# A two-layer graph network kernel: turns written out, the next layer norm moved to the front of a turn, GpSimd work moved behind masking and F, scores summed by thirds over all tiles

### What is the reference?

```python
def gnn0(x, adj, W1, b1, W2, b2, W3, b3, W4, b4):      # both masks are adj
    q, k = x @ W1.T + b1, x @ W2.T + b2
    att = jnp.einsum('bnd,bmd->bnm', q, k) / 28.0
    dia_att = softmax(where(adj == 0, NEG, att))
    prior_att = softmax(where(adj == 0, NEG, 6.0 * adj))
    fusion_att = softmax(where(adj == 0, NEG, dia_att * prior_att))     # F
    g_x1 = fusion_att @ x @ W3.T + b3
    no_self_att = softmax(where(adj == 1, NEG, att))                    # A
    return g_x1 + no_self_att @ g_x1 @ W4.T + b4

def gnn1(hs, adj, rels, E, ...):                       # rels is adj too
    ctx  = (adj @ (hs @ Wadj.T + badj)) / deg_c + (adj.T @ (hs @ Wrev.T + brev)) / rdeg_c
    ctx += hs @ Wself.T + bself
    rel  = einsum('bij,bijr->bir', adj, E[rels]) @ Wr.T + br * deg      # and the same reversed
    return ctx + rel

h = relu(layernorm(x)); x = x + gnn0(h, adj, ...)
h = relu(layernorm(x)); x = x + gnn1(h, adj, ...)
```

### What does the change do?

The loop is written out as 16 turns. In each turn VectorE makes the sums for the layer norm of turn m where it made the masks of turn n, and the masks and degrees of n right before their scores; it makes F (`fusion`) one result step earlier for tile 0, and A (`off_edge_weights`) ahead of all results. ScalarE makes the norm of m before and between its first steps of `norm1`. GpSimd makes the low halves of m after a wait for the masked scores, and adds the bias for the next turn after a wait for F. The load of x is issued one turn earlier in the queue's order. `att_job` sums over the thirds of the features outermost, and waits for each third of `tT` by itself.

```diff
-        def turns(eng, body, last):
-            body(Turn(0, 0))
-            body(Turn(0, 1))
-            with eng.Fori(1, ST // 2 - 1) as it:
-                body(Turn(it, 0))
-                body(Turn(it, 1))
-            body(Turn(ST // 2 - 1, 0))
-            last(Turn(ST // 2 - 1, 1))
+        def turns(body):
+            for k in range(ST):
+                body(Turn(0, k))
...
 # sync: def turn(t)
-                if more2:
-                    sp.wait_ge(g_xb, t.count(4, 4))
-                    load(t.plus(2))
...
                 for i in range(TILES):
+                    if i == 2 and not is_last(t, 3):
+                        sp.wait_ge(g_xb, t.plus(1).count(4, 4))
+                        load(t.plus(3))
                     wait(sp, v_out, t.count(4, i + 1))
...
 # gpsimd: def turn(t)
-                x1_free(t)
-                for i in range(TILES):
-                    add_bias(t, i)
                 if more:
                     hT_arrived(t.plus(1))
                     for c in range(C):
                         join_hT(c)
+                if more2:
+                    norm0(t.plus(2))
                 for i in range(TILES):
                     rstd_of(t, (v_ve, t.count(4, i + 1)), g_rstd, 1, slice(i, i + 1))
                 if more2:
-                    norm0(t.plus(2))
+                    pool.wait_ge(v_a, t.plus(1).count(3, 3))
                     low_h(t.plus(2))
+                if more:
+                    pool.wait_ge(v_Fn, t.plus(1).count(1, 1))
+                    x1_free(t.plus(1))
+                    for i in range(TILES):
+                        add_bias(t.plus(1), i)
...
 # scalar: def turn(t)
+                if more2:
+                    norm0(t.plus(2), 0)
+                    norm0(t.plus(2), 1)
                 norm1(t, 0)
+                if more2:
+                    high_h(t.plus(2), 0)
                 norm1(t, 1)
+                if more2:
+                    high_h(t.plus(2), 1)
...
                     exp_scores(n)
-                if more2:
-                    norm0(t.plus(2), 0)
-                    norm0(t.plus(2), 1)
                 if more:
                     exp_fusion(n)
-                if more2:
-                    high_h(t.plus(2), 0)
-                    high_h(t.plus(2), 1)
...
 # vector: def turn(t)
-                if more:
-                    masks(n)
+                if more2:
+                    norm0_stats(m)
...
+                if more2:
+                    norm0_shift(m)
                 residual0(t, 0)
...
                 norm1_shift(t, 2)
-                if more:
-                    degrees(n)
...
-                if more2:
-                    norm0_stats(m)
-                if more:
+                if more:
+                    masks(n)
+                    degrees(n)
                     shift_scores(n)
-                if more2:
-                    norm0_shift(m)
                 for q in range(4):
                     split_agg(t, 1, q)
                 if more:
                     edge_rows(n)
                     mean_scales(n)
                     weights(n)
+                    off_edge_weights(n)
                 result_self(t, 0)
+                if more:
+                    fusion(n)
                 result_adj(t, 0)
-                if more:
-                    off_edge_weights(n)
                 result_rev(t, 0)
-                if more:
-                    fusion(n)
...
 # tensor: def att_job(t)
-                pe.wait_ge(s_tT, t.count(3, 3))
                 pe.wait_ge(g_hT, t.count(3, 3))
-                for i in range(TILES):
-                    for c in range(C):
+                for c in range(C):
+                    pe.wait_ge(s_tT, t.count(3, c + 1))
+                    for i in range(TILES):
                         for g in range(2):
                             rows = slice(i * P + g * N, i * P + (g + 1) * N)
                             last = nc.tensor.matmul(ps(B_ATT)[graph(g), i * N:(i + 1) * N], tT[:, c, rows], hT[:, c, rows],
-                                                    start=(c == 0), stop=(c == C - 1))
+                                                    start=(c == 0 and i == 0),
+                                                    stop=(c == C - 1 and i == TILES - 1))
```

More of the change, by code:

```diff
@@ L457, in _ @@
             transpose(hTp, hn[:, 1], slice(0, TILES), hT_in)
-            turns(sp, turn, turn)
+            sp.wait_ge(g_xb, 4)
+            load(Turn(0, 2))
+            turns(turn)
             for par in range(2):
@@ L522, in turn @@
                 more, more2 = not is_last(t, 1), not is_last(t, 2)
-                if isinstance(t.it, int) and t.index == 0:
-                    pool.wait_ge(s_bias, 1)
-                x1_free(t)
-                for i in range(TILES):
-                    add_bias(t, i)
                 if more:
@@ L545, in _ @@
             low_h(Turn(0, 0))
-            turns(pool, turn, turn)
+            pool.wait_ge(s_bias, 1)
+            x1_free(Turn(0, 0))
+            for i in range(TILES):
+                add_bias(Turn(0, 0), i)
+            turns(turn)
         @block.scalar
@@ L728, in _ @@
             copy_af(first)
-            turns(act, turn, turn)
+            turns(turn)
         @block.vector
@@ L1015, in turn @@
                     weights(n)
+                    off_edge_weights(n)
                 result_self(t, 0)
-                result_adj(t, 0)
-                if more:
-                    off_edge_weights(n)
-                result_rev(t, 0)
                 if more:
                     fusion(n)
+                result_adj(t, 0)
+                result_rev(t, 0)
                 result(t, 1)
@@ L1092, in _ @@
             largest(2)
-            turns(dve, turn, turn)
+            turns(turn)
         @block.tensor
@@ L1356, in _ @@
             transpose_largest(2, 6)
-            turns(pe, turn, turn)
+            turns(turn)
 def kernel(**inputs):
```

### What did one profiled run look like?

How to read it: one execution, slowest core, us unless ns; L and a number is a source line. 1 busy time by engine, 2 the same in 40 slices (tenths; PEclk the granted TensorE clock), 3 DMA queues, 4 the chain that set the end, 5 groups by cost and what they waited for, 6 DMA issues and landing times.

```text
span 780.8 us, 17479 instructions
## 1 busy us (share of the span) xinstructions
PE 741.1 (95%) x6461; PEld 455.3 (58%) x6461; DVE 621.2 (80%) x1524; ACT 365.1 (47%) x645; POOL 254.5 (33%) x269
## 2 busy tenths in 40 slices
PE   8887999999999999999999999999999999999888
PEld 5454655656566565655656555665656556565545
DVE  6887969788696978879697886969788796978654
ACT  5654446364444536444454644455464445544230
POOL 2331422416142331615233151523316152333010
PEclk9989999999999999999999999999999999999989
DMA  9613223435232343423134342322434332232121
GB/s 321 177 42 75 51 80 75 130 75 126 53 84 71 74 128 74 128 58 92 53 72 128 74 128 58 92 66 61 126 74 128 70 81 63 62 88 43 41 41 40
DMA packets 123758, 68.31 MB, mean 87 GB/s; under 512 B 99408, under 2 KB 120400, under 8 KB 123728
## 3 DMA queue, kind: packets, MB, share of 16 engines
q1 hardware_dynamic: 123728, 67.91, 34.5%
HBM read 30.93 MB, written 12.58 MB: 56 GB/s over the span
## 4 chain that ended last, share of the span: by engine, by line
PE 60%; DVE 27%; issue 8%; ACT 3%; POOL 1%; DMA 1%; DVEq 1%; POOLq 0%; ACTq 0%
PE bank L1104 46%; PE bank L1177 5%; PE bank L1200 4%; DVE st L737 4%; DVE yz_lo L902 3%; DVE Fn L858 2%; DVE An L843 2%; PE bank L1215 2%; DVE a L820 1%; DVE amax L822 1%; PE bank L1150 1%; DVE a L816 1%; ACT h2n L604 1%; DVE x L891 1%; DVE esum L830 1%
## 5 line engine op out<-in xcount | busy, mean ns | idle before, releaser
L487 POOL TENSOR_TENSOR rstd<-ve,minus_half 128x1 f32<-128x1 f32 (+1 forms) x80 | 69.3, 866 | 356.0 <-DVE ve L800 271.2
L604 ACT ACTIVATE h2n<-x,nmr,rstd 128x384 f16<-128x384 f32 x64 | 45.1, 704 | 133.0 <-DVE nmr L805 132.9
L1177 PE MATMUL bank<-WselfT_hi,h2Tp 128*128 128x384 f16 x384 | 101.9, 327 | 0.0
L498 POOL TENSOR_TENSOR hn<-h,hn 128x384 f16<-128x384 f32 x60 | 62.7, 1073 | 90.3 <-ACT hn L567 90.3
L1104 PE MATMUL bank<-hTp,G_hi 128*128 128x512 f16 x288 | 86.5, 382 | 1.1 <-DVE hTp L755 1.1
L792 DVE SCALAR_TENSOR_TENSOR x<-bank,down,x 128x384 f32<-128x384 f32 x64 | 39.3, 614 | 52.1 <-PE bank L1104 52.0
L669 ACT ACTIVATE yz_hi<-bank 128x256 f16<-128x256 f32 (+1 forms) x128 | 51.9, 488 | 58.5 <-PE bank L1215 58.5
L650 ACT ACTIVATE yz_hi<-bank 128x512 f16<-128x512 f32 x96 | 48.9, 614 | 51.9 <-PE bank L1200 51.9
L1104 PE MATMUL bank<-WadjT_hi,yz_hi 128*128 128x384 f16 x192 | 63.7, 332 | 9.9 <-DVE yz_lo L902 5.1
L507 POOL TENSOR_TENSOR x<-xin,bias 128x384 f32<-128x384 f32 x64 | 66.2, 1064 | 12.1 <-ACT bias L726 12.1
L896 DVE SCALAR_TENSOR_TENSOR yz_lo<-bank,yz_hi 128x512 f16<-128x512 f32 x96 | 59.0, 681 | 13.0 <-ACT yz_hi L650 13.0
(11 more groups left out here) (174 smaller groups left out, 1693.6 us busy)
## 6 DMA issues: line engine op xcount, KB each, us to landing
xin<-in_x SPq DMA_DIRECT2D x16, 768.0 KB, 4.6
out<-x SPq DMA_DIRECT2D x64, 192.0 KB, 2.0
adj_l<-in_adj_lay SPq DMA_DIRECT2D x32, 256.0 KB, 3.9
adj_n<-in_adj_nat SPq DMA_DIRECT2D x32, 128.0 KB, 2.4
w1s<-in_w SPq DMA_DIRECT2D x3, 576.0 KB, 11.7
x<-in_w SPq DMA_DIRECT2D x3, 384.0 KB, 5.3
h2n<-in_w SPq DMA_DIRECT2D x1, 576.0 KB, 7.5
yz_lo<-in_w SPq DMA_DIRECT2D x1, 576.0 KB, 8.3
```

Source lines behind the costliest of these rows:

```text
L487: nc.gpsimd.tensor_tensor(rstd[:, ln, part], ve[:, ln, part], minus_half[:, part], ALU.pow).then_inc(signal, 1)
L498: nc.gpsimd.tensor_tensor(hn[:, t.par, i, 1], h0[:, i], hn[:, t.par, i, 0], ALU.subtract).then_inc(g_h_lo, 1)
L604: nc.scalar.activation(h2n[:, i, 0], x1[:, t.par, i], ACT.Relu, bias=nmr[:, 1, i:i + 1], scale=rstd[:, 1, i:i + 1]).then_inc(s_h2_hi, 1)
L1177: last = nc.tensor.matmul(ps(B_SELF[i], D), lhsT, rhs, start=False, stop=(k == len(g) - 1))
```

### What were the times without the change?

| | before |
|---|---|
| median of 3 runs | 783.37 us |
| the profiled execution, its own time | 782.64 us |
| its span in the trace | 780.8 us |
| TensorE (PE) busy | 741.1 us, 95% |
| VectorE (DVE) busy | 621.2 us, 80% |
| ScalarE (ACT) busy | 365.1 us, 47% |
| GpSimd (POOL) busy | 254.5 us, 33% |
| granted TensorE clock, mean | 0.989 |
| mean busy share of the DMA engines | 34.7% |

### Faster or slower?

New time over old: 0.9947, so faster.

| | before | after |
|---|---|---|
| median, 6 runs each | 783.23 us (781.17 to 783.62) | 778.50 us (776.12 to 779.89) |
| ratio, 95% interval | | 0.9947 (0.9923 to 0.9972) |
| span of the profiled execution | 780.8 us | 774.2 us |
| TensorE busy | 741.1 us | 739.5 us |
| idle time of TensorE, span less busy | 39.7 us | 34.7 us |

The kernel became faster by 0.5%, where 1.7% was forecast. The profiled execution after, 776.12 us, is one of the two quickest of its six, which stand in order of the mean granted clock, from 0.989 (776.12 us) to 0.982 (779.89 us). The two profiles, both at 0.989, differ by 6.6 us of span, more than the medians do (4.7 us).

A forecast was written before the change was run, and what follows sets the result against it. The prediction took TensorE to bound the kernel and summed 783.4 - 6.5 - 6.7 = 770.2 us, with possible 1 us terms either way; it forecast 770 us, between 763 and 779 us.

The forecast's parts named there:

- TensorE bounds the kernel, and the gain is only its idle time: Whole kernel: TensorE is busy 741.1 of 780.8 us and keeps all its work, so only its idle time can be gained.
- 6.5 us for the wait for tT: Ahead of the scores: summing by thirds covers the wait for tT's last third in steady turns, gaining 6.5 of 8.4 us.
- 6.7 us for the wait for F: Ahead of TensorE's transposes of Fn: Fn is ready some 3 us earlier, so all 6.7 us of waiting go.
- GpSimd out of the way: A and F on VectorE no longer run beside GpSimd's subtractions and additions, which helps Fn be ready some 3 us earlier.
- one or two results put behind F: VectorE's order: one or two result steps placed after F help make Fn ready some 3 us earlier.
- the way to the other side: Early norm delays norm1, result steps behind F release banks late, instruction fetches: about 1 us a turn net loss, near 790 us; slower 0.07.
- The 1 us for shorter waits: Written-out turns: waits on constants instead of loop registers may give 1 us more.
- The slower first turn: First turn, where VectorE also splits the weights: being slower may take 1 us back.

### Why was the prediction right in its direction and wrong in its size?

**The cause of the measured outcome.** The change took 14.6 us of TensorE's listed waits away (8.4 us for the last third of tT, which ScalarE copies in thirds for the scores, and 6.7 us for F less the 0.5 that stayed) and put 11.2 us in their place. In 13 turns TensorE waits for VectorE's last result step of tile 0, which frees the bank for its next job, `rev_job(2)`; the list has 0.85 us for each wait, and it costs 1.0 us by the starts of the matmuls. The chain to that step, from the start of tT's last third, takes 16.3 us where TensorE needs 15.3. Two additions of the change make it too long. F's four operations, 1.9 us of VectorE's time, now stand ahead of the step, and GpSimd's subtractions, now beside VectorE's small operations, hold one of them up by 0.72 us. With F put behind that step and all else kept, the wait was gone and the kernel took 763.7 us (ratio to before 0.9745). With the subtractions cut to one column and F left where it was, 0.3 us of the wait was left and the kernel took 767.9 us (0.9818). The kernel after took 778.5 us. So F's place is what makes the wait, and the contention makes most of its size.

**TensorE bounds the kernel, and the gain is only its idle time.** This held: its busy time moved by 1.6 us (741.1 to 739.5), and its idle time fell by 5.0 us. It was not enough. In the steady turns before, a chain through ScalarE and VectorE closed each turn: of the 45.9 us of one turn, the chain ran through TensorE for 27.2 us and through the others for 18.7, from the last third of tT to F. Turns of 44.9 and 45.9 us followed each other before, 45.4 in the mean; a turn took 45.0 us after, and 44.0 with F behind the result step. So there was more to gain than was forecast, 1.4 us a turn, and the change as made got 0.4 of it.

**6.5 us for the wait for tT.** This term failed. The wait went, but it lay beside the chain that closes the turn, not on it. VectorE's work starts from the copy of that last third and from the norm of the last tile behind it, whether TensorE sits idle for 0.44 us meanwhile or not, and in both kinds of turn before, TensorE then stood waiting for F at the end of that chain. With the scores summed by tile again and nothing else undone, the wait for tT returned (8.5 us), the one for the result step fell from 11.2 to 7.2 us, and the time stayed within 1.0 us by medians. Only with F behind the result step did the thirds pay, and then 4.7 us (768.4 against 763.7), not 6.5.

**6.7 us for the wait for F.** The mechanism held: with the sums gone (masks and degrees, 2.0 us and not 1.6, came in their place) and GpSimd out of the way, A's pair of operations fell from 2.22 to 0.84 us and F's from 1.56 to 0.76. F is ready 15.0 us behind the start of tT's last third, in place of 17.6 and 18.6 us in the two kinds of turn before; 3 us was forecast. What failed is the step beside it, that "one or two results put behind F" cost nothing. I took the time for F out of the results of tile 0 without asking who waits for them. TensorE wants the last of them 1.5 us before it wants F, and before the change it had 0.06 us of slack there in one kind of turn and 0.9 in the other. The move was not needed either: with F behind the result step it is ready after 16.5 us, and TensorE wants it after 16.8.

**GpSimd out of the way.** Half right. It left A and F, but its subtractions moved onto the operations ahead of them, which are also on the chain. rdeg_h, 8 columns wide, takes 0.88 us beside them and 0.16 us without them. The Trainium skill, page SBUF — State Buffer, section "Who interferes with whom", says that a VectorE instruction with two SBUF inputs contends with a GpSimd instruction that reads SBUF, and that whichever comes second waits for the other to finish. The trace agrees: in 13 turns the held rdeg_h ended 0.02 us behind the end of the third of four subtractions. With rdeg_h moved out of that stretch, rsd of 4 columns took 0.80 us in its stead, up to the end of the fourth, and the time stayed at 778.5 us.

**Written-out turns, and the way to the other side.** The 1 us for shorter waits was not found: with a loop for ten of the turns the kernel took 778.1 us. The slower first turn was not found either: in the first 95 us TensorE was busy for 81.7 us, and for 80.3 before. The strongest way to the other side had the right mechanism, result steps behind F that release their banks late, at about 1 us a turn more than is gained. The new wait did cost 1.0 us a turn, but the waits that the change took away were worth 1.4. I set it against the gain as an unlikely alternative, when it came together with the gain and ate some three quarters of it (11.2 of 14.6 us of listed waits).

### What carries over to other kernels?

Two waits of one engine in one turn are not two gains: lay the turn out as a race from a common start and compare, for each wait, when each side arrives; a wait that is not on the chain that closes the turn only hands its time to the next one. When an operation is moved ahead on an in-order engine, look at every result that it steps in front of and how much slack its reader has; here the results of tile 0 had 0.06 us in every second turn, and 0.9 in the others. Work that is moved off one engine's critical operations should be followed to where it lands: the contention came back on an operation of 8 columns. And compare the length of a turn between two kernels, not only the listed waits: a wait shown as 0.85 us cost 1.0, and one of 0.3 us a turn was not in the list at all.

### What did the runs show of the hardware that was not expected?

A VectorE operation of 4 or 8 columns with two SBUF inputs takes 0.16 us alone and 0.80 to 0.88 us while GpSimd subtracts 384 columns from SBUF (3.76 us for four), nearly the whole of one such subtraction. An operation of 256 columns with two SBUF inputs that ran in the same stretch, edges, took 0.42 us, its usual time. There it looks as if GpSimd was the one held: edges began 0.06 us ahead of the third subtraction, and in 13 turns that one took 1.13 to 1.15 us where the others took 0.91 to 0.92. No run tests this by taking edges away. Writing out 16 turns raised what the two instruction queues moved from 0.40 to 1.04 MB, and neither TensorE's busy time nor its granted clock of 1.00 in the steady turns shows it.

At the ends of the kernel after the granted clock is lower than in the middle: 0.93 in the first 48 us and 0.93 in the last 49. The six runs of the kernel after differ by 3.8 us, in the order of their mean granted clock, 0.989 to 0.982, and the change brings 4.7. The clock does not tell everything: the kernel before took 781.23 us at 0.987 in one run and 782.84 at 0.989 in another.
